# Attention scores of four heads as four 32-row tiles, shift rows in one arm of a branch, probabilities eight units deep

### What is the reference?

```python
q = _split_heads(_lora_linear(x, Wq, Aq, Bq), b, n)   # 16 heads of 8
k = _split_heads(_lora_linear(x, Wk, Ak, Bk), b, n)
v = _split_heads(_lora_linear(x, Wv, Av, Bv), b, n)
attn = jnp.einsum('bhnd,bhmd->bhnm', q, k) * SCALE
attn = jax.nn.softmax(attn, axis=-1)
out = jnp.einsum('bhnm,bhmd->bhnd', attn, v)
```

### What was edited?

Each head has its own 32-row tile, so a step's four heads are four matmuls in the four row tiles of the array, into the four banks of two units; the step waits once for the exponentials that free both units. The shift rows leave the stacks of q and k and become tiles of their own, added by four more matmuls in the wide arm of a branch that every step now has; the other arm has the four score matmuls alone. The flag is read once per batch, and the work of `largest` in the wide case stands in a branch ahead of the batch's steps. The probabilities' ring has eight units (DEPTH) in place of four. The heads are laid out by group in the weights, the stacks are loaded by 16 transfers in place of 8 (each half as large) and two of zeros, and the rows of ones are four small tiles.

```diff
-STACK_LOADS = 2 + 2 * 2 * PARTS
+STACK_LOADS = 2 * 2 * HPG
+DEPTH = 8
...
-        shift_one = sb("shift_one", [PARTS, SEQ])
-        shift_zero = sb("shift_zero", [PARTS, SEQ])
+        shift_one = sb("shift_one", [PARTS, P])
...
-        probs = sb("probs", [P, 4, 2, SEQ])
+        probs = sb("probs", [P, DEPTH, 2, SEQ])
...
-            for par in range(2):
-                for s in range(2):
-                    sp.dma_start(stack_k[TWIN * s + PAIRS * HD:TWIN * s + STACK, par, :, :].bitcast(F32),
-                                 shift_one[:].unsqueeze(1).to_broadcast([PARTS, HEAD_PAIRS, SEQ])) \
-                        .then_inc(stack_ones_set, 16)
+            for j in range(HPG):
+                sp.dma_start(shift_k[QUAD * j:QUAD * j + PARTS, :].bitcast(F32), shift_one[:]).then_inc(stack_ones_set, 16)
...
-                for c in range(2):
-                    for s in range(2):
-                        at = TWIN * s + c * PARTS * HD
+                src = parts_dram[1][par].rearrange("i (d h) n -> (i d) h n", d=HD)
+                for j in range(HPG):
+                    for c in range(2):
+                        at = QUAD * j + c * PARTS * HD
                         sp.dma_start(stack_k[at:at + PARTS * HD, par, first:first + n, :].bitcast(F32),
-                                     src[:, s * HEAD_PAIRS + first:s * HEAD_PAIRS + first + n, :]).then_inc(loaded, 16)
+                                     src[:, j * GROUPS + first:j * GROUPS + first + n, :]).then_inc(loaded, 16)
...
-                for s in range(2):
-                    sp.dma_start(stack_q[TWIN * s + PAIRS * HD:TWIN * s + STACK, par, :, :].bitcast(F32),
-                                 shift_zero[:].unsqueeze(1).to_broadcast([PARTS, HEAD_PAIRS, SEQ])) \
-                        .then_inc(stack_loaded[par], 16)
...
+            def score_bank(par, u, j):
+                return unit_of(par, 2 * u + j // 2)[:, j % 2, :]
+
+            def quad(b, par, u, shifted):
+                g, mt = u // NT, u % NT
+                for j in range(HPG):
+                    rows = slice(QUAD * j, QUAD * (j + 1))
+                    last = nc.tensor.matmul(score_bank(par, u, j), stack_k[rows, par, g, mt * P:(mt + 1) * P],
+                                            stack_q[rows, par, g, :], start=True, stop=not shifted,
+                                            tile_position=(QUAD * j, 0))
+                    if not shifted and j % 2:
+                        last.then_inc(s1_ready, 1)
...
-                def scores(b, par, w):
-                    g, mt, half = w // (2 * NT), (w // 2) % NT, w % 2
-                    wait(pe, exp1_done, UNITS * b + max(w - 2, w // 2 - 1))
-                    q = g * (HPG // 2) + half
-                    for i in range(2):
-                        rows = slice(TWIN * i, TWIN * i + STACK)
-                        last = nc.tensor.matmul(unit_of(par, w)[:, i, :], stack_k[rows, par, q, mt * P:(mt + 1) * P],
-                                                stack_q[rows, par, q, :], start=True, stop=True, tile_position=(TWIN * i, 0))
-                    last.then_inc(s1_ready, 1)
+            def scores(b, par, u, flag):
+                g, mt = u // NT, u % NT
+                wait(pe, exp1_done, UNITS * b + 2 * u - 1)
+                with pe.If(flag == 1):
+                    quad(b, par, u, True)
+                    for j in range(HPG):
+                        rows = slice(QUAD * j, QUAD * j + PARTS)
+                        last = nc.tensor.matmul(score_bank(par, u, j), shift_k[rows, :], shift_q[rows, g, :],
+                                                start=False, stop=True, tile_position=(QUAD * j, 0))
+                        if j % 2:
+                            last.then_inc(s1_ready, 1)
+                with pe.Else():
+                    quad(b, par, u, False)
...
-                for v in range(last_step):
-                    scores(b, par, 2 * v + 1)
-                    scores(b, par, 2 * v + 2)
+            def steps(b, par, flag):
+                scores(b, par, 0, flag)
+                for v in range(last_step + 1):
+                    if v < last_step:
+                        scores(b, par, v + 1, flag)
                     if v:
                         outputs(b, par, v - 1)
                     elif not is_first(b):
                         outputs(b - 1, 1 - par, last_step)
                     between(b, par, v)
-                scores(b, par, UNITS - 1)
-                outputs(b, par, last_step - 1)
+            def attend(b, par):
+                wait_apart(pe, wide_ready, b + 1)
+                wait_apart(pe, stack_loaded[par], STACK_LOADS * loads(b, par))
+                flag = pe.value_load(wide[0:1, par:par + 1], min_val=0, max_val=1)
+                with pe.If(flag == 1):
+                    largest(b, par)
+                with pe.Else():
+                    pe.sem_inc(max1_ready, HEADS * NT)
+                    pe.sem_inc(shiftT_ready, 1)
+                steps(b, par, flag)
                 if is_last(b):
                     outputs(b, par, last_step)
-                else:
-                    largest(b + 1, 1 - par)
-                    scores(b + 1, 1 - par, 0)
...
-                    wait(act, pv_done, GROUPS * NT * b + w // 2 - 1)
-                    nc.scalar.activation(probs[:, w % 4, :, :], unit_of(par, w)[:], ACT.Exp).then_inc(exp1_done, 1)
+                    wait(act, pv_done, GROUPS * NT * b + w // 2 - DEPTH // 2 + 1)
+                    nc.scalar.activation(probs[:, w % DEPTH, :, :], unit_of(par, w)[:], ACT.Exp).then_inc(exp1_done, 1)
```

More of the change, by code:

```diff
@@ L41 @@
 PAIRS = PARTS * PARTS
-STACK = PAIRS * HD + PARTS
-TWIN = 64
-HEAD_PAIRS = HEADS // 2
 HIGH = 0xFFFFF000
-STACK_LOADS = 2 + 2 * 2 * PARTS
+STACK_LOADS = 2 * 2 * HPG
+DEPTH = 8
 UNITS = GROUPS * NT * 2
@@ L182, in build @@
         wide = sb("wide", [1, 2], I32)
[L183 to L186, removed]
+        stack_q = sb("stack_q", [P, 2, GROUPS, SEQ], F32R)
+        stack_k = sb("stack_k", [P, 2, GROUPS, SEQ], F32R)
+        stage_q = sb("stage_q", [P, SEQ], F32R)
+        stage_k = sb("stage_k", [P, SEQ], F32R)
+        shift_q = sb("shift_q", [QUAD * (HPG - 1) + PARTS, GROUPS, SEQ], F32R)
+        shift_k = sb("shift_k", [QUAD * (HPG - 1) + PARTS, P], F32R)
         shift = sb("shift", [P, NT * HEADS])
@@ L307, in build @@
         attn_rstd_done = {n: sem(f"rstd_{n}_done") for n in "tbd"}
-        N_CONST = 13
+        N_CONST = 12
         constants = sem("constants")
@@ L343, in build @@
         shiftT_ready, shiftT_split = sem("shiftT_ready"), sem("shiftT_split")
-        shift_step, pair_staged = sem("shift_step"), sem("pair_staged")
+        shift_step, quad_staged = sem("shift_step"), sem("quad_staged")
         shift_stored, shift_loaded = sem("shift_stored"), sem("shift_loaded")
@@ L430, in load_keys @@
             def load_keys(par, first, n, loaded):
-                for c in range(2):
-                    for s in range(2):
-                        at = TWIN * s + c * PARTS * HD
-                        src = parts_dram[1][par].rearrange("i (d h) n -> (i d) h n", d=HD)
+                src = parts_dram[1][par].rearrange("i (d h) n -> (i d) h n", d=HD)
+                for j in range(HPG):
+                    for c in range(2):
+                        at = QUAD * j + c * PARTS * HD
                         sp.dma_start(stack_k[at:at + PARTS * HD, par, first:first + n, :].bitcast(F32),
-                                     src[:, s * HEAD_PAIRS + first:s * HEAD_PAIRS + first + n, :]).then_inc(loaded, 16)
+                                     src[:, j * GROUPS + first:j * GROUPS + first + n, :]).then_inc(loaded, 16)
             def load_queries(par, first, n, loaded):
-                for c in range(2):
-                    for s in range(2):
-                        at = TWIN * s + c * PARTS * HD
+                for j in range(HPG):
+                    for c in range(2):
+                        at = QUAD * j + c * PARTS * HD
                         src = parts_dram[0][par, c:c + PARTS].rearrange("i (d h) n -> (i d) h n", d=HD)
                         sp.dma_start(stack_q[at:at + PARTS * HD, par, first:first + n, :].bitcast(F32),
-                                     src[:, s * HEAD_PAIRS + first:s * HEAD_PAIRS + first + n, :]).then_inc(loaded, 16)
+                                     src[:, j * GROUPS + first:j * GROUPS + first + n, :]).then_inc(loaded, 16)
             def stack_parts(b, par):
-                here = HPG // 2 if is_first(b) else HEAD_PAIRS
+                here = 1 if is_first(b) else GROUPS
                 wait_apart(sp, pv_done, GROUPS * NT * (b - 1))
-                for s in range(2):
-                    sp.dma_start(stack_q[TWIN * s + PAIRS * HD:TWIN * s + STACK, par, :, :].bitcast(F32),
-                                 shift_zero[:].unsqueeze(1).to_broadcast([PARTS, HEAD_PAIRS, SEQ])) \
-                        .then_inc(stack_loaded[par], 16)
```

(104 more changed lines are left out.)

### Where does the old version spend its time?

How to read it: one execution, slowest core, us unless ns; L and a number is a source line. 1 busy time by engine, 2 the same in 40 slices (tenths; PEclk the granted TensorE clock), 3 DMA queues, 4 the chain that set the end, 5 groups by cost and what they waited for, 6 DMA issues and landing times.

```text
span 477.6 us, 9506 instructions
## 1 busy us (share of the span) xinstructions
PE 436.0 (91%) x3026; PEld 224.9 (47%) x3026; DVE 250.8 (53%) x916; ACT 318.4 (67%) x433; POOL 137.5 (29%) x176
## 2 busy tenths in 40 slices
PE   5998999866998999999999999999999999689990
PEld 3776787642232343344243244244334334467880
DVE  0376775664334476466466466466556145530552
ACT  2665574003698889888889889988988999112330
POOL 7021122123002023422422522512403322550675
PEclk9999998996799999999999999999999999989996
DMA  7493000029494395395296297198098000004750
GB/s 212 98 289 90 27 0 2 2 88 164 109 169 50 112 136 68 126 166 72 94 178 90 75 171 93 39 193 110 22 195 109 18 1 22 6 24 113 222 166 30
DMA packets 36335, 47.19 MB, mean 99 GB/s; under 512 B 6512, under 2 KB 26876, under 8 KB 35272
## 3 DMA queue, kind: packets, MB, share of 16 engines
q1 hardware_dynamic: 34248, 43.64, 46.7%
q0 software_dynamic: 2048, 3.07, 1.9%
HBM read 28.26 MB, written 20.02 MB: 101 GB/s over the span
## 4 chain that ended last, share of the span: by engine, by line
PE 71%; DVE 9%; SPq 7%; issue 4%; ACT 3%; POOL 3%; DMA 2%; DVEq 1%; POOLq 0%; ACTq 0%
PE pv L865 23%; PE unit L850 15%; PE misc L735 4%; PE unit L559 3%; PE unit L620 2%; PE unit L976 2%; PE unit L598 2%; PE misc L768 2%; ACT probs L1502 2%; PE misc L780 2%; SPq L382 2%; PE misc L797 2%; PE misc L743 2%; PE unit L607 1%; SPq L412 1%
## 5 line engine op out<-in xcount | busy, mean ns | idle before, releaser
L1502 ACT ACTIVATE probs<-unit 128x1024 f32<-128x1024 f32 x256 | 250.4, 1030 | 47.4 <-PE unit L850 31.4
L865 PE MATMUL pv<-probs,v 128*32 128x512 f32 x1024 | 138.1, 612 | 1.7 <-DVE oT L1189 0.7
L850 PE MATMUL unit<-stack_q,stack_k 34*128 34x512 f32 x512 | 99.6, 458 | 4.8 <-ACT probs L1502 2.5
L850 PEld LDWEIGHTS unit<-stack_q,stack_k 34*128 34x128 f32 x512 | 41.0, 187 | 60.7 <-ACT probs L1502 44.6
L865 PEld LDWEIGHTS pv<-probs,v 128*32 128x32 f32 x1024 | 20.3, 108 | 46.7 <-issue 27.7
L1636 POOL DMA_INDIRECT dispatch<-rows,slot x32 | 32.6, 1018 | 30.4 <-DVE slot L1298 18.9
L1620 POOL TENSOR_TENSOR rstd_t<-eps_t,half_power 128x4 f32<-128x4 f32 x8 | 8.4, 1056 | 96.3 <-DVE eps_b L1219 96.3
L559 PE MATMUL unit<-ident,identb 128*128 128x256 bf16 x230 | 29.1, 286 | 1.2 <-DVE abs_all L1088 0.4
L1132 DVE TENSOR_SCALAR parts_k<-misc 128x512 uint32<-128x512 uint32 x8 | 5.5, 692 | 39.1 <-PE misc L735 39.1
L285 POOL TENSOR_SCALAR norm_f_eps<-norm_f_moments 128x4 f32<-128x4 f32 x8 | 1.8, 226 | 83.7 <-DVE norm_f_moments L278 83.7
L1020 DVE TENSOR_REDUCE neg_max<-unit 128x1 f32<-128x128 f32 (+3 forms) x32 | 15.6, 488 | 19.5 <-PE unit L599 18.7
(11 more groups left out here) (192 smaller groups left out, 653.3 us busy)
## 6 DMA issues: line engine op xcount, KB each, us to landing
stack_k<-parts_dram_k SPq DMA_DIRECT2D x28, 256.0 KB
stack_q<-parts_dram_q SPq DMA_DIRECT2D x28, 256.0 KB
parts_dram_k<-parts_k SPq DMA_DIRECT2D x8, 512.0 KB, 2.8
parts_dram_q<-parts_q SPq DMA_DIRECT2D x8, 512.0 KB, 2.8
dispatch<-empty_row SPq DMA_DIRECT2D x1, 2080.0 KB, 11.9
oT<-in_L_attn_x SPq DMA_DIRECT2D x8, 256.0 KB, 4.1
wi<-in_L_ffn_wi SPq DMA_DIRECT2D x8, 256.0 KB, 3.6
wo<-in_L_ffn_wo SPq DMA_DIRECT2D x8, 256.0 KB, 3.3
```

Of the source, the lines that this page charges most:

```text
L850: last = nc.tensor.matmul(unit_of(par, w)[:, i, :], stack_k[rows, par, q, mt * P:(mt + 1) * P], stack_q[rows, par, q, :], start=True, stop ...
L865: last = nc.tensor.matmul(pv[QUAD * j:QUAD * (j + 1), :], v1[:, par, mt, g * HPG + j, :], probs[:, (2 * v + j // 2) % 4, j % 2, :], start= ...
L1502: nc.scalar.activation(probs[:, w % 4, :, :], unit_of(par, w)[:], ACT.Exp).then_inc(exp1_done, 1)
```

### How fast was the old version?

| what | value |
|---|---|
| median of 3 runs | 479.85 us (478.98 to 480.0) |
| the profiled execution, its time | 479.41 us |
| its span | 477.6 us |
| TensorE matmul busy | 436.0 us (91%) |
| ScalarE busy | 318.4 us (67%) |
| VectorE busy | 250.8 us (53%) |
| exponentials (L1502), 256 | 250.4 us, mean 1030 ns |
| outputs (L865), 1024 matmuls | 138.1 us busy |
| scores (L850), 512 matmuls | 99.6 us busy |

### Did it help?

The edit cost 3.1% of the run time.

The changed kernel takes 494.28 us (median of 4 runs, 492.47 to 495.95), the kernel before 479.42 us beside it (478.02 to 480.0). The ratio is 1.0314, with a 95% interval of 1.0268 to 1.0359: slower by about 15 us. The forecast was 463 us, in a range of 453 to 475.

What follows compares the result with a forecast made beforehand. TensorE was taken to set the pace in the attention batches, with ScalarE's own work limiting the gain. Of 4.8 us saved a batch, 2.1 would return, 17 us over eight: 479.9 - 17 gives 463 us, range 453 to 475.

Steps and rivals of the forecast that it cites:

- The branch per step should be nearly free: In every step: a branch costs almost nothing, since one at the batch boundary left the distance at 1.01 us, outputs alone.
- this way to a slower kernel: Four-head scores no faster than two pairs, each branch adds 0.15 us, 128 steps add 19 us: 499 us; chance of slower 0.15.
- 0.36 us: In each step's scores on TensorE: estimated cost of four heads in four 32-row tiles run together, in place of 0.66 us.
- the row that it named: The probabilities' sums, already run as four tiles side by side: eight matmuls in 1.00 us.
- The saving: TensorE's time in the attention batches falls by 0.3 us a step, 4.8 us a batch.
- the coarse ring: Three score units, now refilled two at a time, so ScalarE runs dry in steps with long extra work; no separate size.
- about half: Share of TensorE's 4.8 us a batch expected as kernel time: 2.1 us a batch, 17 us over eight.
- the front: Before the first scores: fewer broadcast rows save perhaps 1 us, twice as many loads cost as much; nothing counted.
- The eight-deep probabilities: In the attention batches: deeper probabilities take away a few short waits, counted inside the 2.1 us a batch.

### Why was the prediction wrong?

**The main cause is the branch that each of the 128 steps got, placed behind the wait for the exponential.** The changed kernel took 494.3 us; without the branch and its wide arm it took 472.0 us, 1.1% less than the kernel before. With the branches and arms kept and only the wait moved behind the branch it took 482.1 us, so more than half of what the branch and its arm cost was the branch's place (12.7 of 20 us by the ratios). The pure case is the distance of the first two score steps of a batch, which holds one exponential: 1.96 us with the branch behind the wait, 1.70 us without a branch, 1.70 us with the wait behind it. That is 0.26 us, on the path from TensorE to ScalarE and back.

**"The branch per step should be nearly free" is the step that failed.** It rested on one place in the trace of the kernel before, where a register load and a branch lay between outputs and scores and the distance was the 1.01 us of the outputs alone. The row was read rightly, but the branch in it stands ahead of the wait for the exponential, and eight matmuls were running over it. In the changed kernel TensorE waits for exponentials ahead of the scores for 26.6 us in all, where it waited for 2.5 us, and what stands behind such a wait is bare. The counter-test was a branch in each step of the kernel before, where TensorE is the one that is late: behind the wait too, with an almost empty unused arm, it took 3 us in all (ratio 1.0064, 1.0015 to 1.0112), and the changed kernel with such an arm took 493.2 us, 21 us above the same kernel without branches. The prediction did name this way to a slower kernel, at 0.15 us in every step and together with four-head scores that are no gain. The branch did cost, 0.26 us where the wait is unmet and not in every step; the scores were a gain.

The Trainium skill, page "Advanced Engine Details and Errata", section "Control Flow Timing", has about 108 ns for a compare-and-branch and about 51 ns for a branch that is always taken. By these figures a step's way through the second arm would cost some 0.1 to 0.16 us, an estimate from that page; the trace shows 0.26 us behind a wait, so the measurement is above the estimate and decides, and no added distance where the branch runs ahead of the wait.

**The instructions of the unused arms were not in the sum.** The profile counts 20 instruction fetches on one of its two queues before, 37 in the changed kernel, 21 without the branch, 22 with the branch and an empty wide arm. At the loop's back edge TensorE issues nothing for 4.26 us with full arms, for 1.05 us with the empty one and for 0.99 us without the branch. Emptying the arm while the branch stayed behind the wait did not shorten the kernel measurably (493.2 us), so this is the lesser part; its executions ran at a lower granted clock (0.921 to 0.934 against 0.937 to 0.948), so what the stall alone is worth stays open. With the wait behind the branch, what is left above the kernel without branches is 9.5 us over six batches (225.6 against 216.1 us). Of this 4.8 us are idle time ahead of the batches' first scores (7.1 against 2.3 us), 3.3 us of it at the back edge. The granted clock over the six batches was 0.95 against 0.98, and no run takes the remainder further apart. That a taken branch breaks sequential prefetch, and stalls on a fetch of the target's page if that is not among the two at hand, is what the Trainium skill says on the page "Runtime: NRT & Kernel Launch", section "Instruction fetch mechanics"; the fetch counts and the stall agree with it.

**The order at the batch boundary was overlooked.** The forecast took a batch as sixteen equal steps. The kernel before keeps one unit of scores for the slot ahead of a batch's second-last outputs. The changed kernel issues scores in fours, has none left for that slot, and then issues two score steps in a row, the second of which waits 1.45 us for the exponential of the first, while ready outputs stand behind it in the queue. ScalarE idles for 2.06 us at such a boundary and for 5.56 us at the loop's back edge, where it idled for 0.44 us. With the next batch's first scores moved ahead of those outputs the kernel took 484.2 us (10 us less than the changed kernel); with that and no branch, 465.9 us (6 us less than without the branch alone).

**The clock took a share.** The mean granted clock was 0.970 before and 0.938 in the changed kernel; it fell to 1.2 GHz after TensorE's waits at the boundaries, where eight matmuls of outputs then took 1.94 in place of 1.06 us. Over six batches of the attention it was 0.93 against 0.99 before. Without the branch and with the next batch's first scores moved ahead of the outputs the mean was 0.970 again. The clock wasn't varied alone, so its share stays inside those of the branch and the order and is not known.

**What held, and what was mis-sized.** Four 32-row tiles do run together: 0.44 us for four heads in place of 0.66. The forecast put down 0.36 us without a working; the row that it named, eight outputs in 1.00 us, would have given 0.50. The saving was 0.22 us a step where 0.3 was put down. That ScalarE and the coarse ring leave about half of it held: with branch and order both mended six batches took 211.3 us in place of 221.9, 1.8 us a batch, half of 16 x 0.22, against 2.1 expected. The whole kernel then gained 12 us (ratio 0.9751, 0.9725 to 0.9776) of the 17 forecast, in part by the size of the saving. Counting nothing for the front was nearly right: the stretch ahead of the attention's batches was 1.4 us longer. The eight-deep probabilities went with ScalarE's waits for outputs, 14.7 us between 120 and 400 us before and under 2 us in the changed kernel, while its waits for scores rose from 17.3 to 30.2 us; their effect alone wasn't tried.

### What carries over to other kernels?

Put a branch ahead of the wait, not behind it. In this kernel a branch between an unmet wait and the work that it releases was paid each time, 0.26 us, and a branch that hides while its engine is the late one becomes bare once the change makes that engine quick. When units of work are made coarser, go through the order at the ends of the loop by hand, since a slot that was filled by half a unit is empty now. A never-taken arm in every step also makes the program longer; here the loop's back edge cost 4.26 us with full arms and 1.05 us with an almost empty one.

### What did the runs show of the hardware that was not expected?

- A branch on TensorE behind a wait that isn't yet met: 0.26 us; the same branch ahead of the wait: nothing that the distance of two score steps shows (1.70 us, as without a branch).
- A branch right behind the read of its flag at a batch's start was not hidden by that move: 0.55 to 0.91 us of idle time ahead of the first scores wherever the wait stood, 0.17 to 0.67 us without the branch.
- Four 512-column matmuls in four 32-row tiles start 0.44 us ahead of the next group, four in two pairs of 64-row tiles 0.66 us: 1.5 times as fast, not the twice that one turn in place of two would give.
- A loop body with the full arms stalled TensorE for 4.26 to 4.51 us at the back edge in three kernels (37 or 38 instruction fetches each), one with empty arms for 1.05 us (22 fetches), one without the branches for 0.99 us (21).
